# Mamba steps: the Y products of two steps in one block, out products and square sums one step later

**Profile.** The page is one execution under the profiler, slowest core; times in us unless marked ns, Lnnn a source line. Parts: engine busy times, 40 slices in busy tenths (PEclk is TensorE's granted clock), DMA queues, the critical chain, the costliest instruction groups (busy, mean ns, idle before and its releaser), DMA issues.

```text
span 3988.7 us, 56164 instructions
## 1 busy us (share of the span) xinstructions
PE 3051.0 (76%) x20580; PEld 2004.3 (50%) x20580; DVE 2499.0 (63%) x4747; ACT 1148.5 (29%) x2205; POOL 680.5 (17%) x641
## 2 busy tenths in 40 slices
PE   5874438856567889999999797978978888666852
PEld 4552335744456546666666444344354467444542
DVE  3345873577768379999999644655542366787123
ACT  2222311012223156666666311111111122332100
POOL 1111110000000135555555300000000000000012
PEclk8786768977778699999999897988978999766776
DMA  1001044000000133333333300000000000000122
GB/s 42 0 0 34 8 107 124 7 0 0 0 11 8 52 92 103 104 104 103 104 102 106 97 10 2 0 1 0 1 16 0 0 1 0 21 16 8 43 91 80
DMA packets 109290, 159.36 MB, mean 40 GB/s; under 512 B 25909, under 2 KB 63994, under 8 KB 108218
## 3 DMA queue, kind: packets, MB, share of 16 engines
q1 hardware_dynamic: 106202, 148.54, 13.0%
q0 software_dynamic: 2944, 8.92, 0.7%
HBM read 145.87 MB, written 11.53 MB: 39 GB/s over the span
## 4 chain that ended last, share of the span: by engine, by line
PE 46%; issue 35%; DVE 11%; POOL 3%; DMA 2%; ACT 1%; SPq 0%; DVEq 0%; POOLq 0%; ACTq 0%
PE banks L2033 6%; PE banks L1990 5%; PE banks L1995 5%; PE banks L2385 4%; PE banks L1365 3%; PE banks L1608 2%; PE banks L2394 2%; PE banks L2022 2%; PE banks L369 2%; PE banks L2003 1%; DVE work L403 1%; PE banks L425 1%; POOL work L201 1%; PE banks L2420 1%; PE banks L345 1%
## 5 line engine op out<-in xcount | busy, mean ns | idle before, releaser
L201 POOL TENSOR_TENSOR work<-work,mhalf 128x1 f32<-128x1 f32 x144 | 79.9, 587 | 2023.9 <-DVE work L229 2023.9
L2127 DVE SCALAR_TENSOR_TENSOR work<-banks,weights,work 128x496 f32<-128x496 f32 (+2 forms) x408 | 298.2, 733 | 68.7 <-ACT work L2086 46.1
L425 PE MATMUL banks<-ident,work 128*128 128x128 f32 x640 | 114.9, 361 | 198.4 <-DVE work L967 111.5
L2033 PE MATMUL banks<-work 128*128 128x256 f32 x1024 | 255.1, 392 | 1.0 <-DVE work L2215 1.0
L2385 PE MATMUL banks<-work 128*96 128x512 f32 x512 | 241.6, 616 | 4.7 <-ACT work L2596 4.7
L1995 PE MATMUL banks<-work,weights 128*128 128x512 f32 x512 | 242.2, 596 | 2.9 <-ACT work L2091 2.9
L1990 PE MATMUL banks<-work,weights 128*128 128x512 f32 x512 | 242.6, 596 | 0.0
L2515 DVE TENSOR_TENSOR work<-banks,weights 96x512 f32<-96x512 f32 x256 | 158.8, 679 | 125.8 <-PE banks L2385 125.3
L2269 POOL TENSOR_TENSOR work<-work 128x512 f32<-128x512 f32 x128 | 165.7, 1295 | 303.0 <-PE banks L2022 301.5
L425 PEld LDWEIGHTS banks<-ident,work 128*128 128x128 f32 x640 | 108.2, 194 | 210.3 <-DVE work L967 116.2
L2033 PEld LDWEIGHTS banks<-work 128*128 128x128 f32 x1024 | 184.0, 189 | 29.9 <-issue 1.5
(11 more groups left out here) (389 smaller groups left out, 6338.3 us busy)
## 6 DMA issues: line engine op xcount, KB each, us to landing
weights<-in_mamba_in SPq DMA_DIRECT2D x128, 258.5 KB, 2.7
work<-decay_rows SPq DMA_DIRECT2D x256, 128.0 KB, 3.0
weights<-in_mamba_out SPq DMA_DIRECT2D x128, 129.0 KB, 2.1
work<-in_moe_w1v SPq DMA_DIRECT2D x12, 768.0 KB, 13.7
weights<-in_moe_w SPq DMA_DIRECT2D x16, 352.0 KB, 3.6
work<-in_moe_w SPq DMA_DIRECT2D x12, 384.0 KB, 14.4
x<-in_x SPq DMA_DIRECT2D x1, 2048.0 KB, 8.6
work<-in_ctx SPq DMA_DIRECT2D x32, 64.0 KB, 1.9
```

Source lines behind the costliest of these rows:

```text
L425: ins = pe.transpose(m.bank(j, u // 4)[:, (u % 4) * P:(u % 4 + 1) * P], m.pr[:, j, u * P:(u + 1) * P], m.ident[:])
L2033: ins = pe.matmul(m.flat(6 + t // 2)[:, (t % 2) * D:(t % 2 + 1) * D], of_tile(m.h4[:, n % 4, :], t), m.wos[:, n % 2, :], start=(c == 0 and ...
L2127: ins = dve.scalar_tensor_tensor(y3[:, :, shift:S], x3[:, :, 0:S - shift], tap[:, 3 - shift:4 - shift], y3[:, :, shift:S], ALU.mult, ALU.add)
```

**Old kernel.**

- time, median of 3 runs: 3987.33 us (3982.47 to 3993.01)
- profiled execution: 3990.36 us; span on the core 3988.7 us, granted TensorE clock 0.835 on average
- busy over the span: TensorE 3051.0 us (76%), its weight loads 2004.3 us (50%), VectorE 2499.0 us (63%), ScalarE 1148.5 us (29%), GpSimd 680.5 us (17%)
- Mamba steps: about 1431 to 2264 us of the span
- clock in the steps: 1.00 of full speed between 1500 and 2250 us

**Task.**

```python
decay = jnp.exp(jnp.where(mask[None, None, :, :, None], diff, -jnp.inf))
scores = jnp.einsum('bcihn,bcjhn->bcijh', C_c, B_c) * decay * dt_c[:, :, None, :, :]
Y_diag = jnp.einsum('bcijh,bcjhp->bcihp', scores, x_c)
...
yh = (Y_diag + Y_off).reshape(b, l, H, P) + D_param[None, None, :, None] * x
yr = yh.reshape(b, l, D_INNER)
hidden = yr * jax.nn.silu(gate)
var = jnp.mean(hidden * hidden, axis=-1, keepdims=True)
hidden = hidden * lax.rsqrt(var + EPS) * norm_w
return hidden @ out_proj_w
```

**Modification.** The Y products of steps s-4 and s-3 are made together in every even round s and none in odd rounds; they fill two halves of the same two PSUM banks. VectorE's work behind them (`hid2`, `hid4`) is done for both steps in even rounds. The out products, the norm weights' scaling, the squares and their sums move one round later (`OUT_LAG` 4 to 5, `SQ_LAG` 4 to 5, `ACC_LAG` 5 to 6), and the rings of `xdt`, `sx`, `x2` and `g2` get one place more. The square sums of a group move from round 5 to round 7 of the next group and from a spare part of a Y bank to the bank of the next round's x projection, which therefore waits for VectorE to have read them (`ms_kept`).

```diff
+OUT_LAG, SQ_LAG, ACC_LAG, SS_AT = 5, 5, 6, 7
...
+    m.rows, m.ed, m.sx = ar.take([4, 512]), ar.take([8, 512]), ar.take([3, 512])
+    m.y, m.x2, m.g2 = ar.take([2, 512]), ar.take([5, 512]), ar.take([5, 512])
+    m.xdt, m.h2, m.h4, m.sq, m.acc = ar.take([3, 512]), ar.take([512]), ar.take([4, 512]), ar.take([2, 512]), ar.take([2, 512])
...
 # l6_pe, x projection of round s
             pe.wait_ge(*L.after("in_loaded%d" % (n % 4), 16 * (n // 4 + 1)))
+            if n % CT == SS_AT + 1 and n >= CT:
+                pe.wait_ge(*L.after("ms_kept", n // CT))
...
 # l6_pe, behind the two projections
+        if s >= CT + SS_AT and s % CT == SS_AT:
+            g = s // CT - 1
+            pe.wait_ge(*L.after("sq_summed", CT * (g + 1)))
+            pe.wait_ge(*L.after("conv3", min(s, STEPS)))
+            for t in range(4):
+                ins = pe.matmul(m.flat(5 * ((s + 1) % 2))[:, t:t + 1], of_tile(m.acc[:, g % 2, :], t), m.ones_col, start=True, stop=True)
+            ins.then_inc(L.s("ss_ready"), 1)
...
 # l6_pe, behind the transposes
-        if 0 <= n < STEPS:
-            pe.wait_ge(*L.after("xdt_kept", n + 1))
-            pe.wait_ge(*L.after("weighted", n + 1))
-            if n >= 1:
-                pe.wait_ge(*L.after("hid2_kept", n))
-            for t in range(4):
-                for e in range(2):
-                    for b in range(2):
-                        rows, at = slice(64 * b, 64 * b + 64), (2 * t + e) * S
-                        ins = pe.matmul(m.flat(3 + b)[64 * e:64 * e + 64, t * S:(t + 1) * S], m.xdt[rows, n % 2, at:at + S],
-                                        m.sx[rows, n % 2, at:at + S], start=True, stop=True)
-            ins.then_inc(L.s("yT_ready"), 1)
+        if s % 2 == 0:
+            for n in (s - 4, s - 3):
+                if not 0 <= n < STEPS:
+                    continue
+                pe.wait_ge(*L.after("xdt_kept", n + 1))
+                pe.wait_ge(*L.after("weighted", n + 1))
+                if n >= 2:
+                    pe.wait_ge(*L.after("hid2_kept", n // 2 * 2))
+                for t in range(4):
+                    for e in range(2):
+                        for b in range(2):
+                            rows, at, col = slice(64 * b, 64 * b + 64), (2 * t + e) * S, 256 * (n % 2) + t * S
+                            ins = pe.matmul(m.flat(3 + b)[64 * e:64 * e + 64, col:col + S], m.xdt[rows, n % 3, at:at + S],
+                                            m.sx[rows, n % 3, at:at + S], start=True, stop=True)
+                ins.then_inc(L.s("yT_ready"), 1)
...
 # l6_dve, behind cap and xdt
-        n = s - 3
-        if 0 <= n < STEPS:
+        for n in (s - 4, s - 3) if s % 2 == 0 else ():
+            if not 0 <= n < STEPS:
+                continue
             dve.wait_ge(*L.after("out_loaded%d" % (n % 4), 16 * (n // 4 + 1)))
-            dve.wait_ge(*L.after("yT_ready", n + 1))
+            dve.wait_ge(*L.after("yT_ready", min(STEPS, n // 2 * 2 + 2)))
```

More of the change, by code:

```diff
@@ L1840, in l6_places @@
     m.aexp = ar.take([MH])
-    m.rows, m.ed, m.sx = ar.take([4, 512]), ar.take([8, 512]), ar.take([2, 512])
-    m.y, m.x2, m.g2 = ar.take([2, 512]), ar.take([4, 512]), ar.take([4, 512])
-    m.xdt, m.h2, m.h4, m.sq, m.acc = ar.take([2, 512]), ar.take([512]), ar.take([4, 512]), ar.take([2, 512]), ar.take([2, 512])
+    m.rows, m.ed, m.sx = ar.take([4, 512]), ar.take([8, 512]), ar.take([3, 512])
+    m.y, m.x2, m.g2 = ar.take([2, 512]), ar.take([5, 512]), ar.take([5, 512])
+    m.xdt, m.h2, m.h4, m.sq, m.acc = ar.take([3, 512]), ar.take([512]), ar.take([4, 512]), ar.take([2, 512]), ar.take([2, 512])
     m.wos, m.raw = ar.take([2, D]), ar.take([4, D])
@@ L1847, in l6_places @@
     m.bn4, m.mv4, m.va4, m.rs4 = ar.take([4, 6]), ar.take([4, 2]), ar.take([4]), ar.take([4])
-    m.bcy = m.x2.rearrange("p a n -> p (a n)").rearrange("p (u v n) -> p u v n", u=2, v=2)
-    m.bc2 = m.g2.rearrange("p a n -> p (a n)").rearrange("p (u v n) -> p u v n", u=2, v=2)
+    m.bcy = m.x2[:, 0:4, :].rearrange("p a n -> p (a n)").rearrange("p (u v n) -> p u v n", u=2, v=2)
+    m.bc2 = m.g2[:, 0:4, :].rearrange("p a n -> p (a n)").rearrange("p (u v n) -> p u v n", u=2, v=2)
     m.dtv, m.dta = (m.h4[:, 2 * a:2 * a + 2, :].rearrange("p a n -> p (a n)").rearrange("p (t h) -> p t h", h=MH) for a in range(2))
@@ L1977, in l6_pe @@
     products(3)
-    for s in range(STEPS + OUT_LAG + 2):
+    for s in range(STEPS + SS_AT + 1):
         if s < STEPS:
@@ L2002, in l6_pe @@
             for t in range(4):
-                ins = pe.transpose(XT[:, t * P:(t + 1) * P], of_tile(m.x2[:, n % 4, :], t), m.ident[:])
+                ins = pe.transpose(XT[:, t * P:(t + 1) * P], of_tile(m.x2[:, n % 5, :], t), m.ident[:])
             ins.then_inc(L.s("x2T_ready"), 1)
-        n = s - 3
[L2006 to L2009, removed]
-            for t in range(4):
-                ins = pe.matmul(m.flat(3)[:, 256 + t:257 + t], of_tile(m.acc[:, g % 2, :], t), m.ones_col, start=True, stop=True)
-            ins.then_inc(L.s("ss_ready"), 1)
-        if 0 <= n < STEPS:
-            pe.wait_ge(*L.after("xdt_kept", n + 1))
-            pe.wait_ge(*L.after("weighted", n + 1))
-            if n >= 1:
-                pe.wait_ge(*L.after("hid2_kept", n))
-            for t in range(4):
-                for e in range(2):
-                    for b in range(2):
-                        rows, at = slice(64 * b, 64 * b + 64), (2 * t + e) * S
-                        ins = pe.matmul(m.flat(3 + b)[64 * e:64 * e + 64, t * S:(t + 1) * S], m.xdt[rows, n % 2, at:at + S],
-                                        m.sx[rows, n % 2, at:at + S], start=True, stop=True)
-            ins.then_inc(L.s("yT_ready"), 1)
+        if s % 2 == 0:
[13 more added lines that the diff above has]
+                ins.then_inc(L.s("yT_ready"), 1)
         n = s - OUT_LAG
@@ L2088, in l6_act @@
             act.wait_ge(*L.after("g_ready6", n + 1))
[L2089 to L2092, removed]
+            if n >= 5:
+                act.wait_ge(*L.after("hid4_kept", n - 4))
+            act.activation(m.g2[:, n % 5, :], G, ACT.Silu).then_inc(L.s("g2_kept"), 1)
+        n = s - OUT_LAG + 1
         if 0 <= n < STEPS:
@@ L2110, in l6_act @@
             act.wait_ge(*L.after("conv3", n + 1))
[L2111 to L2114, removed]
+            if n >= 5:
+                act.wait_ge(*L.after("x2T_ready", n - 4))
+                act.wait_ge(*L.after("hid2_kept", n - 4))
+            act.activation(m.x2[:, n % 5, :], m.y[:, n % 2, :], ACT.Silu).then_inc(L.s("x2_kept"), 1)
             if n % 4 == 0:
@@ L2178, in l6_dve @@
         cap(n)
-    for s in range(STEPS + 15):
+    for s in range(STEPS + SS_AT + 10):
         if s < STEPS:
@@ L2188, in l6_dve @@
             dve.wait_ge(*L.after("x2T_ready", n + 1))
-            if n >= 2:
-                dve.wait_ge(*L.after("yT_ready", n - 1))
+            if n >= 3:
+                dve.wait_ge(*L.after("yT_ready", n - 2))
             dts = m.dt[:, 4 * g:4 * g + 4, 2 * c:2 * c + 2].unsqueeze(3).to_broadcast([P, 4, 2, 64])
-            dve.tensor_tensor(m.xdt[:, n % 2, :].rearrange("p (t e c) -> p t e c", t=4, e=2),
+            dve.tensor_tensor(m.xdt[:, n % 3, :].rearrange("p (t e c) -> p t e c", t=4, e=2),
                               XT.rearrange("p (t e c) -> p t e c", t=4, e=2), dts, ALU.mult).then_inc(L.s("xdt_kept"), 1)
-        if s >= CT + 5 and s % CT == 5:
+        if s >= CT + SS_AT and s % CT == SS_AT:
             g = s // CT - 1
             dve.wait_ge(*L.after("ss_ready", g + 1))
-            dve.wait_ge(*L.after("yT_ready", min(s - 2, STEPS)))
-            dve.tensor_scalar(m.ms, m.flat(3)[:, 256:260], 1.0 / DI, 1e-5, ALU.mult, ALU.add).then_inc(L.s("ms_kept"), 1)
-        n = s - 3
-        if 0 <= n < STEPS:
+            dve.tensor_scalar(m.ms, m.flat(5 * ((s + 1) % 2))[:, 0:4], 1.0 / DI, 1e-5, ALU.mult, ALU.add).then_inc(L.s("ms_kept"), 1)
+        for n in (s - 4, s - 3) if s % 2 == 0 else ():
+            if not 0 <= n < STEPS:
+                continue
             dve.wait_ge(*L.after("out_loaded%d" % (n % 4), 16 * (n // 4 + 1)))
-            dve.wait_ge(*L.after("yT_ready", n + 1))
+            dve.wait_ge(*L.after("yT_ready", min(STEPS, n // 2 * 2 + 2)))
             if n >= 1:
@@ L2205, in l6_dve @@
             for b in range(2):
-                h2, x2 = (v.rearrange("p (t b i) -> p t b i", t=4, b=2)[:, :, b] for v in (m.h2, m.x2[:, n % 4, :]))
+                h2, x2 = (v.rearrange("p (t b i) -> p t b i", t=4, b=2)[:, :, b] for v in (m.h2, m.x2[:, n % 5, :]))
                 ins = dve.scalar_tensor_tensor(h2, x2, w["l6_out"][:, n % 4, D:D + 1],
-                                               m.flat(3 + b)[:, 0:256].rearrange("p (t i) -> p t i", t=4), ALU.mult, ALU.add)
+                                               m.flat(3 + b)[:, 256 * (n % 2):256 * (n % 2) + 256].rearrange("p (t i) -> p t i", t=4),
+                                               ALU.mult, ALU.add)
```

(20 more changed lines are left out.)

**Outcome.** About level: a run takes 0.46% less time than it did.

The changed kernel takes 3971.34 us, median of five runs (3966.15 to 3972.23), against 3987.33 us before, now also of five runs (3982.47 to 3995.61). The medians differ by 16.0 us. The ratio, taken over all ten runs, is 0.9954, with a 95% interval of 0.9937 to 0.9970: faster by 0.46%.

What follows compares the result with a forecast made beforehand. The prediction took TensorE to bound the Mamba stage. A likeliest gain of 17 us, less 4 us of waits for VectorE and 2 us at the pipeline's end, gave 11 to 12 us gained, 3976 us, between 3961 and 3990 us.

Steps and rivals of the forecast that it cites:

- TensorE is the bound: Mamba stage: one step is 6.42 us of TensorE work with no wait between; TensorE busy for all of 700 us.
- the out products behind the block lay bare a weight load: Out products behind the 64x64 block: about 0.2 us of their 1.92 us is a bare load, hidden in odd steps.
- The start of the Y block: The 0.62 us of Y products hold a start and an end, 0 to 0.2 us, paid once by a block of two.
- likeliest gain of 17 us: Mamba stage: 0.2 to 0.4 us saved for each of 64 pairs, 13 to 25 us, likeliest 17 us.
- The new waits: Three projections into the bank of the square sums wait for VectorE, 1 to 2 us each, about 4 us.
- the tail of the pipeline: End of the Mamba stage: the last pair leaves the pipeline some 2 us later.
- 17 - 4 - 2: Whole kernel: 17 us gained by pairs, less 4 us of VectorE waits and 2 us at the end, 11 to 12 us.
- The way to a slower kernel: Even steps: doubled VectorE work delays next transposes 0.5 us a pair, 32 us lost against 17, 4002 us; slower: chance 0.13.

**Why the prediction was right, and where its terms were off.**

**The main cause.** The kernel gained because TensorE, which had no idle time in the Mamba steps, changes between 64x64 and 128x128 tiles half as often. A block of Y products costs 0.155 us beyond its instructions, and the out products behind it take 0.19 us longer than behind transposes. Two steps now pay this once instead of twice and take 12.49 us instead of 12.84, 0.35 us less. With the Y products of one step put ahead of the transposes and those of the other behind them, so that there were two blocks again and all else of the change stayed, two steps took 12.79 us, and the kernel 3984.6 us against 3988.6 us for the kernel before; the changed kernel took 3971.3 us against 3987.3. With two blocks in each step of the kernel before instead of one, and the same products, it rose by 38 us to 4026.7 us. With everything of the change but the pairing, it took 3985.9 us. So passages are paid for, not products, lags or buffers.

**That TensorE is the bound, right.** The prediction started from 6.42 us of TensorE's work in each round, end to end. With everything of the change but the pairing, VectorE was busy for 581 us in 700 us instead of 657, and the rounds kept their 6.42 us.

**That the out products behind the block lay bare a weight load, right.** The prediction put about 0.2 us on the out products behind the small tiles, since their first weight load starts only when their first matmul is due, while the projections' load starts ahead. Out products that follow transposes take 1.73 us, those behind the block 1.92 us, in the same kernel. With the transposes put between block and out products, all out products took 1.73 us, the transposes behind the block 0.59 us in place of 0.44, and the kernel 3963.0 us. The extra time is about that of the first load of what follows: 0.19 us with loads of 190 ns, 0.15 us with loads of 141 ns. In the changed kernel, transposes that had to wait for VectorE until just before they were due, with 128x128 tiles on both sides, took 0.58 us, 0.14 us more: a load laid bare has about the same price without a change of tile size. The Trainium skill, TensorEngine Tiling (Array Packing), section Key Properties, says that changing the tiling mode, not just the tile, drains TensorE. The trace agrees in that the change costs time, 0.15 to 0.19 us each way here; no run shows a drain as such. The runs fit a load that doesn't start under tiles of another size; they don't show what inside the engine holds it back.

**The start of the Y block, too small.** The prediction let the block hold a start and an end of 0 to 0.2 us, paid once instead of twice; its likeliest gain of 17 us leaves about 0.07 us for them, and 0.27 us for a pair. Blocks of 16, 32 and 64 instructions took 0.39, 0.62 and 1.09 us, which is 0.0147 us each and a fixed 0.155 us. The pair gains 0.35 us, and 64 pairs 22 us.

**The new waits, too large.** The prediction allowed 1 to 2 us for each of the three projections that wait until VectorE has read the square sums, 4 us in all, and 2 us for the tail of the pipeline. The projection lost 0.28 us each time; with the transposes near it the three places cost 2.2 us. So VectorE was less late in its step than estimated. The tail cost 2.3 us (28.88 us from the last projection to the end of the Mamba steps before, 31.20 us after), but the first six rounds, with fewer blocks of Y products and one block of out products fewer, gave back 2.2 us.

**The sum.** Predicted were 17 - 4 - 2, 11 to 12 us and 3976 us; the Mamba steps became 18.3 us shorter, and the medians differ by 16.0 us. Between round 6 and the last projection lie 60.5 pairs, worth 21.2 us; with 2.2 us lost around the square sums and 0.5 us in small differences, 18.4 us are left there (779.1 us before, 760.6 us after), and start and tail cancel. The direction was right. The gain of a pair was put too low and the waits too high, so both larger errors went the same way and nothing cancelled; the range, 3961 to 3990 us, was wide enough for them, and wide enough for no gain at all.

**The way to a slower kernel.** VectorE's doubled work in even rounds was to delay the next transposes by 0.5 us a pair. In the steady part they take 0.44 us. They were late only in the rounds after the square sums, by up to 0.28 us, and in the last rounds, where the pipeline runs empty.

**What to carry to other kernels.**

Where TensorE is the bound, as here, count how often its stream changes the tile size, and gather the small-tile products of several steps into one block if a ring and half a PSUM bank can be spared. Let what follows the block be the operation with the shortest first weight load: transposes behind the block instead of out products were worth 0.05 us a pair, 3.0 us of the 6.2 us by which the Mamba steps were then shorter than with the change as it is (818.7 us against 824.9). The rest came from shorter waits around the square sums and at the two ends. A weight load that starts together with its matmul, in a stream where others start ahead, marks such a place in the timeline; it can also mark an engine that came late, as VectorE does here after the square sums.

**What the runs showed of the hardware that was not expected.**

Besides its instructions a 64x64 block costs a fixed 0.155 us, about as much as the exit to transposes (0.15 us), though its own loads are listed with 134 ns each; with four tiles of the array in turn, a further instruction of 64 columns costs 0.0147 us. Going from one operation to another within 128x128 tiles (projection to transposes, transposes to out products) showed no such cost: transposes behind a projection took 0.44 us, 0.11 us for each of four, and out products behind transposes 1.73 us, 0.216 us for each of eight.
